# A transformer block on eight cores: fifteen filler products taken out of TensorE's queue

## Chip, cores and metric

The kernel runs on 8 cores of one Trainium2 chip, four on each of its two dies. All eight run the same program on different data and exchange nothing. The metric is the device time of the slowest core in microseconds (us). The engines are TensorE (PE in the rows, with its weight loads as PEld), VectorE (DVE), ScalarE (ACT), GpSimd (POOL) and SyncE (SP), which here issues the transfers.

## What is computed

One block of a diffusion transformer with modulation from a condition vector: layer norm, linear attention with rotary embedding and a gate, a residual, then layer norm and a gated feed-forward part whose weights are rounded to three values. Batch 2, 2048 tokens of 256 numbers. Cut to what matters:

```python
h = _layernorm(x) * (1 + ca) + sa
q = elu(apply_rope(h @ Wq.T + bq)) + 1.0      # 16 heads of 16
k = elu(apply_rope(h @ Wk.T + bk)) + 1.0
v = h @ Wv.T + bv
g = sigmoid(h @ Wg.T + bg)
# over chunks of 64 tokens, S and Z carried along:
S = S + einsum('bhtd,bhte->bhde', ki, vi); Z = Z + ki.sum(axis=2)
num = einsum('bhtd,bhde->bhte', qi, S)
den = einsum('bhtd,bhd->bht', qi, Z)[..., None] + 1e-06
out = gi * num / den
x = x + ga * (out @ Wo.T + bo)
h = _layernorm(x) * (1 + cb) + sb
x = x + gb * ((silu(h @ wu.T) * (h @ wg.T)) @ wd.T)   # wu, wg, wd: three values each
```

## The kernel before, in words

Each core owns 512 tokens of one batch, as two groups of 256 (two tiles of 128 tokens each). For the attention state it also projects keys and values of the tokens ahead of its own, up to six more groups; where there are fewer, a factor of zero takes their place, so every core does the same work. Group 6 and 7 in the code are the core's own, `i` = 0 and 1 in what follows the projections.

Each engine has one queue, and its order is written out by hand at the end of the engine's block. Engines meet in semaphores alone: `wait_ge(name, n)` holds the engine's queue until the count is reached. There is no scheduler. The part around the change is the way from the attention numerators to the feed-forward part:

- `numerator(i)` (L1270) ends the numerators and denominators of group `i` in PSUM. VectorE's `gate_num` (L874 to L878) and `divide` (L886) make the attention output `o` of them.
- `turn_output(i, s)` waits for both halves of `o` (`o_made`) and transposes tile `s` in two instructions (L1130, a product with the identity `ident`, which lies in `small`). ScalarE's `attention_rows` (L564) copies the result to `o_t`.
- `sum_kv(1)` (L1229) sums keys and values of the second group; VectorE's `mask_state` (L861) reads the result.
- `project_output(i, s)` (L1295) waits for the copies and multiplies by the output weights. VectorE's `residual` (L894 to L901) adds the input and takes the statistics.
- `turn_norm(0, s)` (L1308) transposes the normalised rows that VectorE's `normalise_second` (L906, printed as `k_pre`, whose memory they share) made. `modulate` runs on ScalarE (L572, L575) and on VectorE (L913 to L917), and VectorE's `modulate_low` (L922) gives the last operand of `up_gate(0, 0)` (L1330, L1331), the first products of the feed-forward part. From there on TensorE has the products of two groups: 16 to an `up_gate`.
- VectorE's queue also holds `ternary(n)` (L852), a 128x1024 cut of a weight to three values, between these steps.

Filler products stand in TensorE's queue at two kinds of places. At the start of the kernel they lie between the first turns. Later ones lie behind the numerators: `fill_masked` and `fill_copied`, which differ only in what they wait for. All go through `fill` (L1073), a full 128x128x128 fp32 product of the constant `mean_mat` with itself into a corner of bank 2 that nothing reads. An fp32 product leaves two records in the trace, a transpose one.

Of the kernel before, what the change touches and what calls it, by code (L numbers as in the profile page):

```python
# [82 lines left out]
def block_kernel(nc, x, small_t, rope_t, w_mod_a, w_mod_t2, w_mod_b, w_k, w_v, w_qg, b_attn, w_out, b_out, w_up, w_gate, w_down,  # L83
                 mask_t, out):
    ctx = ExitStack()
    with ctx:
# [983 lines left out]
        def _(pe):  # L1070
            def fill(start=False):

                nc.tensor.matmul(bank[2][:, 3 * P:4 * P], mean_mat[:], mean_mat[:], start=start, stop=True, skip_group_check=True)  # L1073
# [10 lines left out]
            def fill_masked():  # L1084

                pe.wait_ge(pre_masked, 1)
                fill()

            def fill_copied():

                pe.wait_ge(o_copied, TILES)
                fill()
# [96 lines left out]
            def project_half(kind, g):  # L1189

                n = HALF[kind, g]
                pe.wait_ge(*((wv_hi_made, DC) if kind == "v" else (wqg_hi_made, DC)))
                if n:
                    pe.wait_ge(half_read, n)
                project(g, V if kind == "v" else G, by_tile(VALUE), half_projected, (wv_lo_made, DC) if kind == "v" else (wqg_lo_made, DC))
# [65 lines left out]
            def numerator(i):  # L1261

                pe.wait_ge(pre_masked, 1)
                for s in range(TILES):
                    for h in range(DC):
                        for u in range(2):
                            f = slice(QF * u, QF * (u + 1))
                            for c in range(2):
                                toks = slice((2 * s + c) * CS, (2 * s + c + 1) * CS)
                                last = nc.tensor.matmul(ps_num[u][CS * c:CS * (c + 1), DC * s + h], q_t[f, i, h, toks],  # L1270
                                                        pre_state[f, h], start=False, stop=True, skip_group_check=True)
                last.then_inc(num_made, 1)

            def turn_output(i, s):

                pe.wait_ge(o_made, 2 * (i + 1))
                if i == 0:
                    pe.wait_ge(pre_masked, 1)
                    pe.wait_ge(h32_made, GROUPS)
                    pe.wait_ge(q_copied, 1)  # L1280
                else:
                    pe.wait_ge(*((num_gated, 2 * OG) if s else (half_read, len(HALVES))))
                turn_tile(ps_o[i][s], o[:, i, s]).then_inc(o_turned, 1)
# [129 lines left out]
            numerator_states(0)  # L1413
            numerator(0)
            project_half("v", 7)
            fill_masked()
            fill_masked()
            fill_masked()
            fill_masked()
            turn_output(0, 0)  # L1420
            fill_masked()
            turn_output(0, 1)
            sum_kv(1)
            project_output(0, 0)
# [2 lines left out]
            project_half("g", 7)  # L1427
            numerator_states(1)
            numerator(1)
            fill_copied()  # L1430
            fill_copied()
            fill_copied()
            fill_copied()
            fill_copied()
            fill_copied()
            fill_copied()
            fill_copied()
            fill_copied()
            turn_output(1, 0)
            fill_copied()  # L1440
            turn_output(1, 1)
            turn_norm(0, 0)
            turn_norm(0, 1)
# [70 lines left out]
```

## Time and profile before

| what | value |
| --- | --- |
| time, median of 3 runs | 95.69 us (95.38 to 96.02) |
| profiled execution, its own time | 95.26 us |
| span of its slowest core (core 2) | 93.5 us |
| spans of the eight cores | 92.7 to 93.5 us |
| busy: TensorE, VectorE, ScalarE, GpSimd | 84.2, 76.3, 61.2, 55.4 us |

The time of a run is that of the slowest core and lies some 1.8 us above the longest span, as a span goes from the first to the last instruction only. A chain of waits is read backwards from the last instruction: each step names what released it, or the instruction before it on its engine. A row of a timeline gives start, duration, engine, line, operation, output and input, how many instructions are merged, and in brackets how long the engine was idle before and what ended that. A row of stretches gives from and to, the length, the busy us of TensorE, its loads, VectorE, ScalarE and GpSimd (each with its number of instructions), the granted clock of TensorE as a share of full speed, the share of the DMA engines and GB/s. Durations of merged rows overlap by the pipeline's depth; the distance of two starts is the better measure of pace.

### The profile page before, as it was taken

To read this page: it belongs to the slowest core of one execution; us is meant where nothing else is said; L and a number is where in the kernel's file an instruction comes from. 1 tells how busy PE (TensorE), PEld (TensorE's weight loads), DVE (VectorE), ACT (ScalarE), POOL (GpSimd) and SP (SyncE) were. 2 spreads that over 40 slices of the span, in tenths; PEclk is the share of its full clock that TensorE was granted. 3 is DMA by queue.
4 is the path that set the end of the run, shared out by engine and by line. 5 is a ranking of instruction groups with operands and counts; after the bars stand their busy time and mean duration, and the time that the engine had idled before them with its cause. 6 is when DMAs were issued, how large, how long until landed. Compare 5 with 4: busy or idle time off the path is not lost.

```text
span 93.5 us, 2457 instructions; the slowest of 8 cores (92.7 to 93.5 us)
## 1 busy us (share of the span) xinstructions
PE 84.2 (90%) x938; PEld 72.9 (78%) x938; DVE 76.3 (82%) x195; ACT 61.2 (65%) x108; POOL 55.4 (59%) x64
## 2 busy tenths in 40 slices
PE   3308999899999999999999999999989999999960
PEld 3208996776888988888988897889968988888850
DVE  0195997999999999999879999999999775990560
ACT  5126284999899899999979847250764875964000
POOL 7233033599689859939898990685003148598420
PEclk9999999999999999999999999999999999999999
DMA  2979999999999300000000000000000000000033
GB/s 22 295 92 330 286 323 331 355 354 316 330 340 316 129 0 0 0 0 7 0 0 7 4 0 0 7 0 11 0 0 0 0 0 7 0 0 0 0 106 118
DMA packets 4419, 9.54 MB, mean 102 GB/s; under 512 B 436, under 2 KB 2100, under 8 KB 4024
## 3 DMA queue, kind: packets, MB, share of 16 engines
q1 hardware_dynamic: 4408, 9.40, 32.0%
q8 instruction: 7, 0.11, 0.5%
q14 instruction: 4, 0.03, 0.1%
HBM read 8.87 MB, written 0.52 MB: 101 GB/s over the span
## 4 chain that ended last, share of the span: by engine, by line
PE 81%; DVE 8%; DMA 4%; issue 2%; POOL 1%; ACT 1%; DVEq 0%
PE bank L1161 27%; PE bank L1330 8%; PE bank L1331 8%; PE bank L1130 7%; PE bank L1073 7%; PE bank L1174 5%; PE bank L1350 4%; PE bank L1348 4%; DMA x_sb<-in_x 4%; PE bank L1208 4%; PE bank L1105 2%; PE bank L1295 2%; DVE stats L687 2%; PE bank L1258 1%; PE bank L1229 1%
## 5 line engine op out<-in xcount | busy, mean ns | idle before, releaser
L356 POOL TENSOR_TENSOR turned<-turned 128x512 f32<-128x512 f32 x10 | 14.8, 1490 | 0.9 <-DVE turned L716 0.8
L1330 PE MATMUL bank<-n_hi,w 128*128 128x256 f16 x64 | 14.1, 272 | 0.3 <-DVE n_lo L922 0.3
L1331 PE MATMUL bank<-n_lo,w 128*128 128x256 f16 x64 | 14.1, 273 | 0.0
L362 POOL TENSOR_TENSOR n_lo<-o,n_hi 128x512 f16<-128x512 f32 x7 | 8.8, 1261 | 6.5 <-DVE n_hi L702 6.5
L1073 PE MATMUL bank<-mean_mat 128*128 128x128 f32 x66 | 11.2, 328 | 1.5 <-POOL mean_mat L332 1.5
L397 POOL TENSOR_TENSOR wa<-n 128x512 f16<-128x512 f32 x7 | 9.1, 1322 | 5.3 <-ACT n L588 5.3
L716 DVE TENSOR_TENSOR turned<-bank,rope 128x1024 f32<-128x1024 f32 x10 | 12.1, 1215 | 0.3
L1161 PE MATMUL bank<-wa_hi,n_hi 128*128 128x256 f16 x80 | 12.0, 273 | 0.0
L1161 PE MATMUL bank<-wa_hi,n_lo 128*128 128x256 f16 x80 | 12.0, 273 | 0.0
L1161 PE MATMUL bank<-wa_lo,n_hi 128*128 128x256 f16 x80 | 12.0, 273 | 0.0
L1073 PEld LDWEIGHTS bank<-mean_mat 128*128 128x128 f32 x66 | 10.3, 241 | 1.6 <-POOL mean_mat L332 1.5
L347 POOL TENSOR_TENSOR rstd<-var_s,minus_half 128x4 f32<-128x4 f32 (+1 forms) x5 | 5.1, 1012 | 8.5 <-DVE var_s L696 8.2
L557 ACT ACTIVATE n<-x_sb,offset,rstd 128x256 f32<-128x256 f32 x16 | 8.5, 592 | 1.7 <-POOL offset L350 1.7
L687 DVE BATCH_NORM_STATS2 stats<-x_sb 128x6 f32<-128x256 f32 x16 | 6.0, 414 | 4.2 <-DMA x_sb<-in_x 4.2
L1130 PE MATMUL bank<-small,n 128*128 128x128 f32 x32 | 5.5, 313 | 4.2 <-ACT n L557 4.2
L1161 PEld LDWEIGHTS bank<-wa_hi,n_hi 128*128 128x128 f16 x80 | 7.5, 100 | 1.9 <-issue 1.0
L1161 PEld LDWEIGHTS bank<-wa_hi,n_lo 128*128 128x128 f16 x80 | 7.7, 98 | 1.0
L1161 PEld LDWEIGHTS bank<-wa_lo,n_hi 128*128 128x128 f16 x80 | 7.8, 98 | 0.9
L583 ACT ACTIVATE n<-bank,silu_scale 128x512 f32<-128x512 f32 x8 | 5.5, 688 | 4.5 <-PE bank L1331 4.5
L852 DVE SCALAR_TENSOR_TENSOR w<-wf,thr,w 128x1024 f16<-128x1024 f32 x6 | 8.4, 1408 | 0.0
L1130 PEld LDWEIGHTS bank<-small,n 128*128 128x128 f32 x32 | 4.1, 159 | 5.1 <-issue 4.9
L1174 PE MATMUL bank<-bias_a,pick 128*128 128x256 f16 x40 | 7.7, 273 | 0.2 <-DVE bias_a L800 0.2
(127 smaller groups left out, 199.3 us busy)
## 6 DMA issues: line engine op xcount, KB each, us to landing
x_sb<-in_x SPq DMA_DIRECT2D x8, 256.0 KB, 7.6
wf<-in_w_up SPq DMA_DIRECT2D x1, 1024.0 KB, 13.3
wf<-in_w_down SPq DMA_DIRECT2D x1, 1024.0 KB, 15.4
wf<-in_w_gate SPq DMA_DIRECT2D x1, 1024.0 KB, 18.6
wmod_t<-in_w_mod_a SPq DMA_DIRECT2D x2, 256.0 KB, 6.5
wa<-in_w_qg SPq DMA_DIRECT2D x1, 512.0 KB, 8.5
wmod<-in_w_mod_b SPq DMA_DIRECT2D x1, 512.0 KB, 9.2
wmod_t<-in_w_mod_t SPq DMA_DIRECT2D x1, 512.0 KB, 16.5
```

What stands on the lines that cost most here:

```text
L356: nc.gpsimd.tensor_tensor(pairs(rot[:, u % 2]), pairs(rot[:, u % 2]), pairs(neg[:, u % 2])[:, :, ::-1], ALU.add)\
L362: nc.gpsimd.tensor_tensor(n1_lo[:, ORDER[k]], h32[:, k % 2], n1_hi[:, ORDER[k]], ALU.subtract).then_inc(n1_lo_made, 1)
L397: nc.gpsimd.tensor_tensor(hid_lo[:, i, 2 * p:2 * p + 2], hid[:, p], hid_hi[:, i, 2 * p:2 * p + 2], ALU.subtract)\
L557: nc.scalar.activation(n1[:, t], x_sb[:, t], ACT.Identity, scale=rstd[:, m:m + 1], bias=offset[:, m:m + 1])\
L716: nc.vector.tensor_tensor(turned[:, u % 2].rearrange("p n (s h f) -> p n s h f", s=TILES, f=DK), heads(ps[:, :]).unsqueeze(1).broadcast_to ...
L852: nc.vector.scalar_tensor_tensor(w3_cut[n], wf_cut[n], thr[:, m:m + 1], w3_cut[n], ALU.is_gt, ALU.mult).then_inc(cut_made[n], 1)
L1073: nc.tensor.matmul(bank[2][:, 3 * P:4 * P], mean_mat[:], mean_mat[:], start=start, stop=True, skip_group_check=True)
L1130: last = nc.tensor.transpose(dst[:, c], src[:, c * P:(c + 1) * P], ident)
L1161: last = nc.tensor.matmul(dst[:, s], n[:, g, c, s * P:(s + 1) * P], w[:, c, cols], start=start and s == 0 and c == 0, stop=stop and c == D ...
L1174: last = nc.tensor.matmul(dst[:, s], pick[:, row], bias_a[:, n], start=False, stop=True, skip_group_check=True)
L1330: nc.tensor.matmul(dst[:, e], w[:, c, ee], h2_hi[:, i, c], start=c == 0, stop=False)
L1331: last = nc.tensor.matmul(dst[:, e], w[:, c, ee], h2_lo[:, i, c], start=False, stop=c == DC - 1)
```

## The change

Fifteen calls are taken out of TensorE's written order: four fillers ahead of `turn_output(0, 0)`, one between it and `turn_output(0, 1)`, nine ahead of `turn_output(1, 0)`, and one between it and `turn_output(1, 1)`. The fillers at the start of the kernel stay. Nothing else is touched.

```diff
@@ -1413,12 +1413,7 @@
             numerator_states(0)
             numerator(0)
             project_half("v", 7)
-            fill_masked()
-            fill_masked()
-            fill_masked()
-            fill_masked()
             turn_output(0, 0)
-            fill_masked()
             turn_output(0, 1)
             sum_kv(1)
             project_output(0, 0)
@@ -1427,17 +1422,7 @@
             project_half("g", 7)
             numerator_states(1)
             numerator(1)
-            fill_copied()
-            fill_copied()
-            fill_copied()
-            fill_copied()
-            fill_copied()
-            fill_copied()
-            fill_copied()
-            fill_copied()
-            fill_copied()
             turn_output(1, 0)
-            fill_copied()
             turn_output(1, 1)
             turn_norm(0, 0)
             turn_norm(0, 1)
```

TensorE's queue at the first place, behind the value projection of group 7 (L1161, L1174), with the removed rows marked; here a product is one row entry, whatever records it leaves:

```order
 L1161 MATMUL bank<-wa_hi,n_lo 128x256 x4
 L1174 MATMUL bank<-bias_a,pick 128x256 x2
-L1073 MATMUL bank<-mean_mat 128x128 x4
-L1130 MATMUL bank<-small,o 128x128 x2
-L1073 MATMUL bank<-mean_mat 128x128
-L1130 MATMUL bank<-small,o 128x128 x2
+L1130 MATMUL bank<-small,o 128x128 x4
 L1229 MATMUL bank<-v_ext,k_own 64x68 x16
 L1295 MATMUL bank<-wo_scaled,o_t 128x256 x4
```

The four turns of `o` now stand together, directly behind the bias products of the projection.

The second place, behind the numerators of the second group (L1258, L1270):

```order
 L1258 MATMUL bank<-state,q_t 64x68 x16
 L1270 MATMUL bank<-pre_state,q_t 64x68 x16
-L1073 MATMUL bank<-mean_mat 128x128 x9
-L1130 MATMUL bank<-small,o 128x128 x2
-L1073 MATMUL bank<-mean_mat 128x128
-L1130 MATMUL bank<-small,o 128x128 x2
+L1130 MATMUL bank<-small,o 128x128 x4
 L1308 MATMUL bank<-small,k_pre 128x128 x4
 L1295 MATMUL bank<-wo_scaled,o_t 128x256 x4
```

The turns of `o` and of the normalised rows are now eight in a row, directly behind the numerators. The queues of VectorE, ScalarE, GpSimd and SyncE are the same as before.

## Rows read from the trace of the kernel before

**Rows 1.** The page of core 2: its span, and the chain's shares by engine.
```profile
span 93.5 us, 2457 instructions; the slowest of 8 cores (92.7 to 93.5 us)
...
PE 81%; DVE 8%; DMA 4%; issue 2%; POOL 1%; ACT 1%; DVEq 0%
```

**Rows 2.** Spans and mean granted clock, by core.
```profile
core 2: 93.5 us, clock 1.000
core 3: 92.7 us, clock 1.000
```

**Rows 3.** Chain of waits, core 2, 55 to 69 us: start, duration, what.
```profile
55.88 0.89 PE bank L1073 x8
...
56.81 0.44 PE bank L1130 x2
...
63.45 0.17 DVE den L874
...
65.15 0.73 DVE k_pre L906 x2
65.88 1.19 DVE w L852
67.08 0.47 DVE turned L913
...
68.23 0.43 DVE n_lo L922
```

**Rows 4.** Timeline of TensorE, and one weight load, core 2, 58 to 69 us.
```profile
58.25 2.06 PE L1295 MATMUL bank<-wo_scaled,o_t 128*128 128x256 f32 x8
...
63.31 2.27 PE L1073 MATMUL bank<-mean_mat 128*128 128x128 f32 x18
65.43 0.38 PE L1130 MATMUL bank<-small,o 128*128 128x128 f32 x2
...
66.53 1.89 PE L1295 MATMUL bank<-wo_scaled,o_t 128*128 128x256 f32 x8
68.71 0.28 PE L1330 MATMUL bank<-n_hi,w 128*128 128x256 f16 x1 [0.30 <-DVE n_lo L922]
...
59.18 0.73 PEld L1295 LDWEIGHTS bank<-wo_scaled,o_t 128*128 128x128 f32 x4 [0.20 <-ACT o_t L564]
```

**Rows 5.** Timeline of VectorE, core 2, at both places.
```profile
57.28 1.27 DVE L852 SCALAR_TENSOR_TENSOR w<-wf,thr,w 128x1024 f16<-128x1024 f32 x1
58.48 0.43 DVE L861 TENSOR_TENSOR kv_m<-bank,mask 128x272 f32<-128x272 f32 x1
...
64.55 0.69 DVE L886 TENSOR_TENSOR o<-gated,rden 128x256 f32<-128x256 f32 x2
```

**Rows 6.** Timeline of ScalarE, core 2, the copies of `o_t`.
```profile
58.76 0.37 ACT L564 ACTIVATE o_t<-bank 128x256 f32<-128x256 f32 x1
...
65.85 0.83 ACT L564 ACTIVATE o_t<-bank 128x256 f32<-128x256 f32 x2 [2.93 <-PE bank L1130]
```

**Rows 7.** Timeline of TensorE at the start: core 2, then core 6.
```profile
7.33 1.09 PE L1130 MATMUL bank<-small,n 128*128 128x128 f32 x4 [4.19 <-ACT n L557]
8.22 3.19 PE L1073 MATMUL bank<-mean_mat 128*128 128x128 f32 x14
11.21 1.06 PE L1130 MATMUL bank<-small,n 128*128 128x128 f32 x4
12.06 2.21 PE L1073 MATMUL bank<-mean_mat 128*128 128x128 f32 x16
...
6.57 1.09 PE L1130 MATMUL bank<-small,n 128*128 128x128 f32 x4 [3.42 <-ACT n L557]
7.45 2.77 PE L1073 MATMUL bank<-mean_mat 128*128 128x128 f32 x14
```

**Rows 8.** The end: core 7's last product; busy us by engine, clock of cores 7, 2.
```profile
89.40 0.27 PE L1350 MATMUL bank<-w,wa 128*128 128x256 f16 x1
...
91.50:92.90 1.40, 0.00 (x0) 0.00 (x0) 0.00 (x0) 0.00 (x0) 0.00 (x0) 0.77 0.23 82
...
90.40:93.40 3.00, 0.03 (x1) 0.00 (x0) 0.85 (x2) 0.00 (x0) 0.00 (x0) 1.00 0.50 174
```

## The prediction

> **What bounds the kernel now.** I read the page first. The span is 93.5 us on core 2, and the chain that ended last is TensorE for 81% of it and VectorE for 8% [rows 1]. So TensorE is the bound, except in short pieces, and a removed TensorE instruction is worth its time only where it lies on the chain. The cores do not end together: core 2 takes 93.5 us and core 3 takes 92.7, so 0.8 us of delay on core 3 would not yet be seen [rows 2].
>
> Then I read the chain in order of time around the two places of the change. At the first, the four filler products (eight records, since one fp32 product leaves two) are in the chain from 55.88 for 0.89 us, and the turn of the attention output starts at 56.81 [rows 3]. At the second, no filler is in the chain. From 63.45 it runs through VectorE alone: the denominators, the quotients, the second normalisation, one ternary cut (L852, 1.19 us), and the modulation down to `n_lo` at L922, which starts at 68.23 for 0.43 us. At 68.71 TensorE starts `up_gate(0, 0)` [rows 3]. The TensorE timeline shows the other side: the nine fillers start at 63.31, the first turn at 65.43, the output projection at 66.53, and ahead of the first L1330 product TensorE stood idle 0.30 us for L922 [rows 4].
>
> **The change, part by part.** It removes 15 filler products and moves no work; each is a full fp32 product of `mean_mat` with itself into a corner of bank 2 that nobody reads. Eight records take 0.89 us, so a record is 0.111 us and a filler 0.22 us [rows 3]. Together that is 15 x 0.22 = 3.3 us of TensorE time. The question is how much of it covers a wait that is there anyway.
>
> First place, four fillers ahead of `turn_output(0, 0)`. They fill 55.88 to 56.77. The turn cannot start before VectorE has written `o`, and the chain starts it at 56.81, 0.04 after the fillers' end [rows 3]. Without them TensorE waits 0.93 us instead of working, and the gain is 0.04 at most, since the turn followed `o` directly.
>
> First place, the fifth filler, between the two turns. It holds the second turn, and all behind it, back by 0.22 us. What is next in TensorE's queue is `sum_kv(1)` and `project_output(0, 0)`, which could start up to 0.22 earlier than the 58.25 of now. But `project_output(0, 1)` then waits for ScalarE: its weight load at 59.18 was already released by the copy of the second half of `o_t` [rows 4], and ScalarE makes that copy from 58.76 to 59.13, behind an exponential in its own queue [rows 6]. So the 0.22 us becomes a longer wait ahead of 59.18. The other reader, `mask_state(1, 0)` on VectorE, sits at 58.48 directly behind the cut that ran from 57.28 for 1.27 us [rows 5], so it does not start earlier either. I take 0 for this part, with -0.22 as the bound if both covers were absent.
>
> Second place, nine fillers ahead of `turn_output(1, 0)`. They start at 63.31 and the turn starts at 65.43. VectorE writes the second half of `o` from 64.55 in two instructions of 0.69 us, the first overlapping the second, so it is done about 64.55 + 0.69 = 65.24 [rows 5]. With the 0.05 us that the first place shows between such a release and the turn, the turn could start at 65.29, 0.14 us earlier. The tenth filler goes too, so `turn_output(1, 1)` and `turn_norm` come 0.14 + 0.22 = 0.36 us earlier, and ScalarE's copies, now at 65.85 [rows 6], follow them.
>
> Who waits for that? On TensorE, eight turns at 0.11 us take it from 65.29 to 66.17, and the projection, which now runs from 66.53 to 68.41 (68.71 less the idle 0.30), then ends at 66.17 + 1.88 = 68.05. Behind it stands `up_gate(0, 0)`, whose wait for L922 ends at 68.71 [rows 4]. That instruction's time is set by VectorE's queue, which has no hole from the denominators to L922 that a turn could shorten: the 128x1024 cut from 65.88 holds VectorE until 67.07, the modulation follows at 67.08, and the turned rows it reads were finished before (the projection behind them in TensorE's queue had begun at 66.53) [rows 3, 4]. So the 0.36 us only lengthens TensorE's wait from 0.30 to 0.66 us. If VectorE had instead been waiting for the turns, the gain would be 0.36. I take 0.
>
> **Sum.** 3.3 us of work removed, all replaced by waits: 0.93 and 0.22 at the first place; at the second, the waits are 65.29 - 63.4 = 1.9 us (VectorE starts on the finished numerator at 63.45 [rows 3]) and the 0.36 us added ahead of 68.71. The path moves by 0, with -0.04 - 0.22 - 0.36 = -0.6 us as the bound from below. The profiled execution took 95.26 us, 1.8 more than its span; that is 0.43 below the median of 95.69, so I make the forecast against the median: 95.7 us.
>
> **What the fillers may have been buying.** From the start of the kernel one can read both levels of TensorE's clock. On core 2, TensorE's first turns begin at 7.33 after an idle stretch of 4.19 us, and 14 filler records start at 8.22 and end where the next turns begin, at 11.21: 0.214 us a record, the 1.2 GHz level; the 16 records from 12.06 take about 2.1 us, 0.13 on average, so within them the pace changes to the 0.111 us of the 2.4 GHz level, at about 12.8 [rows 3, 7]. (The granted clock printed for these slices is 1.00; the durations say otherwise.) The low level thus lasted 5.5 us of work on core 2. On core 6 work begins at 6.57 and the 14 records from 7.45 take 2.77 us, which at 0.214 and 0.111 puts the change near 9.8: 3.2 us [rows 7].
>
> The trace of before never leaves TensorE idle for 1.9 us in the middle. The nearest rows are at the end. On core 7 the last product starts at 89.40; from 91.50 to 92.90 the granted clock is 0.77, which is 2 x 0.23 x 1.4 = 0.64 us at half, so it fell near 92.3, 2.6 us after the last product. On core 2, 3.0 us with almost no product ran at 1.00 throughout [rows 8]. An idle stretch of 2.6 us can bring the fall and one of 3.0 need not. The new one is 1.9 us, shorter than both, and ended by turns.
>
> The Trainium skill ("TensorE: Matmul & The Clock Gate", Part 4, on the transpose) says that transposes do not count as TensorE being busy in the way that products do. By that rule the fillers are more than cover here. No row of this trace isolates turns, so none shows whether it holds. Counted as a mechanism of this kernel, without any page: if turns are as good as nothing, the stretch without products goes from 63.4 to 66.17, or 2.8 us, just over core 7's 2.6; if they are work, it is 1.9.
>
> **The rivals.** *The clock falls at the second place* (the other side). It would fall while the turns or the projection run, near 66 to 67.5. While it is low TensorE does half its work, and by the start of the kernel it stays low for 3.2 to 5.5 us. That costs 1.6 to 2.75 us of TensorE time, of which the wait of 0.66 us ahead of 68.71 absorbs its part: +0.9 to +2.1 us. I lean to the lower end, because the fall would come into work that is already going on, while both rows count from a start after idleness. From there to the end TensorE is the chain, so a loss goes through in full. It decides only if it happens on a core that ends last. For it: the 2.8 us if turns do not count. Against it: 1.9 us is well under the shortest idle stretch that was followed by a fall. On core 2 or 5 it gives 95.7 + 0.9 = 96.6, and up to 97.8. *The clock falls only on cores that end early*: core 3 has 0.8 us of room [rows 2], so +0.9 there gives +0.1, or 95.8. *The waits are not covered*: the -0.6 us of the bound, 95.1. For it speaks only that core 2's covers are thin at the first place; against it, the ends of the waits in rows 3 to 6 name VectorE and ScalarE. That the change does nothing at all cannot be: the order of TensorE's work shows the fillers gone.
>
> **Chances.** No fall and covered waits, 0.52, at 95.7 (own range 95.3 to 96.0, the spread of the runs of before). A fall on early cores only, 0.12, at 95.8. A fall on a core that ends last, 0.30, from 96.6. Uncovered waits, 0.06, at 95.1. The range reaches from 95.2 to 96.9: it leaves out most of the last case and the upper third of the third. About 1% (0.96 us) is what a measurement of this kernel can tell from no change. Faster by that needs more than the bound of -0.6 gives, so 0.03; slower by that is four fifths of the third case, 0.24; within it the rest, 0.73.
>
> **What would show it.** In the profile of the changed kernel, TensorE should be idle about 0.9 us before the first turn of `o` and 1.9 us before the second, both ended by VectorE's L886, and about 0.66 us before the first L1330, ended by L922; VectorE's pieces from the denominators to L922 should keep their distances. TensorE's busy time should fall by about 3.3 us. Records of L1330 and L1331 at 0.11 us apart right behind 68.7 mean that the clock stayed; 0.21 apart for some microseconds, with a granted clock below 1.00 in that stretch, mean that it fell, and then the forecast is wrong if the core in question ends last. If L922 itself comes earlier, my reading of VectorE's queue is wrong.

## The result, and the profile after

| | before | changed |
| --- | --- | --- |
| time, median of 20 runs each | 95.75 us | 96.16 us |
| ratio, 95% interval | | 1.0055 (1.0035 to 1.0074) |
| profiled execution, its own time | 95.26 us | 97.11 us |
| spans of its eight cores | 92.7 to 93.5 us | 93.4 to 95.3 us |

The kernel became 0.4 us slower. In some executions, of the kernel before too, two or more cores of one die show a clock near 0.85 and the time is over 10 us longer; the counts of cores below leave these executions out, and the ratios leave out every one that is over 1.5% above the fastest of its kernel. The profiled execution is the longest of the 20 of the changed kernel, so its stages are read here and not its total; its core 0 also began late (its last numerator product is over at 64.10, against 63.38 on core 2 of before).

The page of the slowest core, core 0: the span, TensorE's share, the granted clock in 40 slices, and the chain's shares.

```profile
span 95.3 us, 2397 instructions; the slowest of 8 cores (93.4 to 95.3 us)
...
PE 83.0 (87%) x908; PEld 70.9 (74%) x908; DVE 76.3 (80%) x195; ACT 60.9 (64%) x108; POOL 55.3 (58%) x64
...
PEclk9999999999999999999999999999669999999998
...
PE 66%; DVE 16%; DMA 8%; issue 4%; ACT 2%; SPq 1%; DVEq 0%
```

The chain of waits of the same core, near its start:

```profile
2.12 7.48 DMA wmod_t<-in_w_mod_a
```

Thirty records fewer (15 products), and two slices in the middle, 29 and 30 of 40, in which the clock is well below its full level. On the page of before all 40 slices are at 9. VectorE's and the DMA's shares of the chain have doubled against [rows 1], but that is not the change: on core 0 the chain begins with this weight transfer of 7.48 us and then runs on VectorE until about 17.6 us, far ahead of the two places. Now spans and mean granted clock by core:

```profile
core 0: 95.3 us, clock 0.979
core 1: 93.4 us, clock 0.978
core 2: 93.7 us, clock 0.982
core 3: 94.4 us, clock 0.982
core 4: 93.6 us, clock 0.977
core 5: 93.5 us, clock 1.000
core 6: 94.3 us, clock 0.982
core 7: 93.4 us, clock 0.982
```

Seven of eight cores have lost about 2% of their clock; core 5 has not. To set it beside the others is the cleanest comparison there is, same program and same execution. In what follows a core "fell" when its clock went to half in the middle of the kernel, and the "hole" is TensorE's idle stretch ahead of the first turn of the second group. TensorE's timeline on core 5 from the numerators on:

```profile
62.50 0.65 PE L1270 MATMUL bank<-pre_state,q_t 64*64 64x68 f32 x32
65.06 0.66 PE L1130 MATMUL bank<-small,o 128*128 128x128 f32 x4 [1.91 <-DVE o L886]
65.55 0.60 PE L1308 MATMUL bank<-small,k_pre 128*128 128x128 f32 x4
66.06 1.97 PE L1295 MATMUL bank<-wo_scaled,o_t 128*128 128x256 f32 x8
68.48 0.28 PE L1330 MATMUL bank<-n_hi,w 128*128 128x256 f16 x1 [0.45 <-DVE n_lo L922]
```

This is the forecast's picture: 1.91 us idle until VectorE's L886, turns at 0.11 us, a wait for L922, and 68.48 - 63.15 = 5.33 us from the end of the numerators to L1330, as on core 2 of before (68.71 - 63.38). Only the wait for L922 is 0.45 us and not 0.66. TensorE's busy time on core 5 is 80.7 us, against 84.4 on the same core of before. On core 2 of the same execution it went otherwise:

```profile
61.92 0.65 PE L1270 MATMUL bank<-pre_state,q_t 64*64 64x68 f32 x32
64.47 1.06 PE L1130 MATMUL bank<-small,o 128*128 128x128 f32 x4 [1.91 <-DVE o L886]
65.33 1.06 PE L1308 MATMUL bank<-small,k_pre 128*128 128x128 f32 x4
66.18 2.79 PE L1295 MATMUL bank<-wo_scaled,o_t 128*128 128x256 f32 x8
```

The hole is the same 1.91 us. But from the first turn of `o` to the first L1308, which is 0.49 us on core 5, it takes 65.33 - 64.47 = 0.86 here, close to the 1.2 GHz level. Core 2's first L1330 is at 68.81, 6.24 us behind its numerators instead of 5.33. On core 7 the windows show how soon the clock fell (columns as in [rows 8]):

```profile
62.10:64.00 1.90, 0.00 (x1) 0.01 (x1) 1.84 (x9) 0.00 (x0) 0.96 (x1) 1.00 0.01 4
64.00:64.40 0.40, 0.40 (x4) 0.40 (x5) 0.40 (x2) 0.00 (x0) 0.00 (x0) 1.00 0.00 0
64.40:66.00 1.60, 1.60 (x9) 1.51 (x8) 1.60 (x3) 1.06 (x3) 0.00 (x0) 0.51 0.00 0
66.00:67.80 1.80, 1.80 (x6) 1.44 (x5) 1.71 (x5) 1.75 (x3) 0.00 (x0) 0.50 0.03 9
67.80:70.00 2.20, 2.20 (x19) 1.86 (x19) 1.88 (x7) 0.75 (x2) 0.61 (x2) 0.99 0.00 0
```

An idle 1.9 us, 0.4 us of turns at the full level, then about 3.4 us at half while TensorE was busy throughout. On core 0 the low level came later, over the projection and the first feed-forward products:

```profile
67.01 3.30 PE L1295 MATMUL bank<-wo_scaled,o_t 128*128 128x256 f32 x8
70.11 0.42 PE L1330 MATMUL bank<-n_hi,w 128*128 128x256 f16 x1
70.32 0.42 PE L1331 MATMUL bank<-n_lo,w 128*128 128x256 f16 x1
...
71.04 0.27 PE L1331 MATMUL bank<-n_lo,w 128*128 128x256 f16 x1
71.15 0.27 PE L1330 MATMUL bank<-n_hi,w 128*128 128x256 f16 x1
```

The projection takes 3.10 us from start to start where core 5 needs 2.42, its wait included, and the first L1330 and L1331 stand 0.21 us apart, later ones 0.11. From the end of the numerators to TensorE's last record core 5 takes 27.05 us and the cores that fell 27.9 to 28.1, except core 3 with 28.7 (below). So a fall costs TensorE 0.9 to 1.05 us in this stretch.

Over the 20 runs, 79 of 160 core executions have a mean granted clock below 0.985, which the fall at the end of the kernel [rows 8] alone does not reach (0.99 or more in every counted execution of the kernel before). Their spans are 93.99 us on average, those of the other 81 93.37, no longer than the 93.5 of the kernel before beside the experiments below. In 18 of the 20 runs the slowest core is one that fell. The difference of the spans, 0.62 us, is smaller than the 0.9 to 1.05. In the two profiles with holes of 1.91 us (this one and that of e1 below) the cores that fell had ended their numerators earlier, by 0.44 and 0.28 us on average, which is about what is missing; whether that is more than chance, two profiles do not show.

### The profile page after: what moved, and what is told of

Same layout as the page of the kernel before. It is cut to its first block, busy times and chain, and to the rows that moved or that the text cites. A ratio compares the mean times of both kernels' runs of the same rounds, so it can differ in the third digit from the quotient of the medians.

```text
span 95.3 us, 2397 instructions; the slowest of 8 cores (93.4 to 95.3 us)
## 1 busy us (share of the span) xinstructions
PE 83.0 (87%) x908; PEld 70.9 (74%) x908; DVE 76.3 (80%) x195; ACT 60.9 (64%) x108; POOL 55.3 (58%) x64
## 4 chain that ended last, share of the span: by engine, by line
PE 66%; DVE 16%; DMA 8%; issue 4%; ACT 2%; SPq 1%; DVEq 0%
PE bank L1161 22%; DMA wmod_t<-in_w_mod_a 8%; PE bank L1330 8%; PE bank L1331 7%; PE bank L1295 6%; PE bank L1130 5%; PE bank L1174 4%; PE bank L1350 4%; PE bank L1348 4%; DVE turned L716 2%; DVE stats L687 2%; DVE o L886 2%; DVE q_own L745 2%; PE bank L1208 1%; DVE k_pre L737 1%
## 5 line engine op out<-in xcount | busy, mean ns | idle before, releaser
L1330 PE MATMUL bank<-n_hi,w 128*128 128x256 f16 x64 | 14.5, 277 | 0.0
L1331 PE MATMUL bank<-n_lo,w 128*128 128x256 f16 x64 | 14.4, 276 | 0.0
L1161 PE MATMUL bank<-wa_hi,n_hi 128*128 128x256 f16 x80 | 12.0, 273 | 0.0
L1161 PE MATMUL bank<-wa_hi,n_lo 128*128 128x256 f16 x80 | 12.0, 273 | 0.0
L1161 PE MATMUL bank<-wa_lo,n_hi 128*128 128x256 f16 x80 | 12.0, 273 | 0.0
L1161 PEld LDWEIGHTS bank<-wa_hi,n_hi 128*128 128x128 f16 x80 | 7.5, 100 | 1.9 <-issue 1.0
L1073 PE MATMUL bank<-mean_mat 128*128 128x128 f32 x36 | 7.3, 382 | 1.5 <-POOL mean_mat L332 1.5
L1174 PE MATMUL bank<-bias_a,pick 128*128 128x256 f16 x40 | 7.6, 273 | 1.0 <-DVE bias_a L800 1.0
L1161 PEld LDWEIGHTS bank<-wa_lo,n_hi 128*128 128x128 f16 x80 | 7.8, 98 | 0.9
L1161 PEld LDWEIGHTS bank<-wa_hi,n_lo 128*128 128x128 f16 x80 | 7.8, 98 | 1.0
L929 DVE SCALAR_TENSOR_TENSOR n<-n,bank 128x512 f32<-128x512 f32 x8 | 5.5, 685 | 3.3 <-PE bank L1331 2.5
L1073 PEld LDWEIGHTS bank<-mean_mat 128*128 128x128 f32 x36 | 7.0, 294 | 1.5 <-POOL mean_mat L332 1.5
```

The costliest lines, as they stand in the source:

```text
L1161: last = nc.tensor.matmul(dst[:, s], n[:, g, c, s * P:(s + 1) * P], w[:, c, cols], start=start and s == 0 and c == 0, stop=stop and c == D ...
L1174: last = nc.tensor.matmul(dst[:, s], pick[:, row], bias_a[:, n], start=False, stop=True, skip_group_check=True)
L1330: nc.tensor.matmul(dst[:, e], w[:, c, ee], h2_hi[:, i, c], start=c == 0, stop=False)
L1331: last = nc.tensor.matmul(dst[:, e], w[:, c, ee], h2_lo[:, i, c], start=False, stop=c == DC - 1)
```

## Experiments

Each was timed beside the kernel before on the same chip. "Fell" counts core executions with a mean granted clock below 0.985; the kernel before has none, in 584 core executions beside these experiments. The hole is given for a core without the delay on VectorE that is described under e5.

| kernel | hole, us | fell | ratio to before (95%) |
| --- | --- | --- | --- |
| changed | 1.91 | 79 of 160 | 1.0055 (1.0035 to 1.0074) |
| e1_first_only | 1.91 | 39 of 72 | 1.0061 (1.0027 to 1.0094) |
| e2_second_only | none | 0 of 88 | 1.0000 (0.9969 to 1.0032) |
| e3_turns_fill | none | 0 of 88 | 1.0019 (0.9982 to 1.0055) |
| e4_half | 0.82 | 0 of 88 | 1.0016 (0.9982 to 1.0050) |
| e5_two_left | 1.27 | 7 of 96 | 1.0008 (0.9964 to 1.0053) |
| e9_one_left | 1.49 | 1 of 64 | 1.0023 (0.9983 to 1.0063) |
| e6_quarters_fill | none | 0 of 96 | 1.0066 (1.0034 to 1.0098) |
| e7_long_filled | none | 0 of 40 | 1.0101 (1.0044 to 1.0157) |
| e8_long_hole | 3.08 | 41 of 48 | 1.0236 (1.0186 to 1.0286) |
| c1_cut_moved | none | 0 of 40 | 1.0110 (1.0056 to 1.0165) |
| c2_four_cut_moved | 0.82 | 0 of 96 | 1.0071 (1.0037 to 1.0104) |

### Which of the two places: e1_first_only, e2_second_only

Against the kernel before, e1 takes out only the ten fillers of the second place, e2 only the five of the first.

```diff
...
-            fill_copied()
             turn_output(1, 0)
-            fill_copied()
             turn_output(1, 1)
```

```diff
...
-            fill_masked()
             turn_output(0, 0)
-            fill_masked()
             turn_output(0, 1)
```

The first is e1, where the dots stand for eight more `fill_copied()`; the second is e2, where they stand for three more `fill_masked()`.

> The five fillers of the first place are kept, the ten of the second are out. Theory (the loss is the fall of TensorE's clock in the idle stretch of 1.9 us behind the second numerators): the same loss as the full change, +0.3 to +0.6 us on the median, about half of the cores with a mean granted clock of 0.975 to 0.982, each of these 0.6 to 0.9 us longer than its neighbours. Rival (the loss comes from the first place, or needs both): no more than +0.1 us and clocks of 1.00.

> The ten fillers of the second place are kept, the five of the first are out. Theory (second place): every core at 1.00, time within 0.1 us of before; TensorE idle about 0.93 us ahead of the first turn of the attention output, and the stretch from the last numerator product to the first L1330 stays 5.33 us. Rival (an idle stretch of 0.93 us is enough for the clock, or the first place's fillers cover something): some cores below 0.99 or +0.2 us or more.

e1 has the whole loss and e2 none of it. In e2, core 1, the first turns wait, and nothing comes later for it:

```profile
57.35 0.66 PE L1130 MATMUL bank<-small,o 128*128 128x128 f32 x4 [0.94 <-DVE o L886]
58.00 0.70 PE L1229 MATMUL bank<-v_ext,k_own 64*64 64x68 f32 x32
58.63 2.21 PE L1295 MATMUL bank<-wo_scaled,o_t 128*128 128x256 f32 x8
...
59.72 0.73 PEld L1295 LDWEIGHTS bank<-wo_scaled,o_t 128*128 128x128 f32 x4 [0.35 <-ACT o_t L564]
```

The 0.94 us is the 0.93 of the forecast, and the projection's eight records now stretch over 2.21 us instead of the 2.06 of [rows 4]: it starts earlier and then waits for ScalarE's copy (0.35 us ahead of the loads at 59.72, against 0.20 in [rows 4]). So the first place's fillers covered a wait and bought nothing.

### Do turns count: e3_turns_fill

```diff
+            def fill_turns():
+                for _ in range(2):
+                    nc.tensor.transpose(bank[2][:, 3 * P:4 * P], mean_mat[:], ident)
...
-                fill()
+                fill_turns()
```

The exchange in the last two lines is made in `fill_masked` and in `fill_copied` alike.

> All 15 later fillers stay at their places, but each is now two transposes of a constant (0.11 us each, 0.22 us together) instead of one fp32 product, so TensorE's time is filled as before with no products in it. If transposes count as work for the clock: time as before, all cores at 1.00. If they count for little, as the page on the clock gate says: the clock falls as in the full change or on more cores, +0.4 to +0.9 us, with no idle stretch in TensorE's timeline.

No core fell. Core 1 of e3, where the hole would be:

```profile
64.22 2.19 PE L1087 MATMUL bank<-small,mean_mat 128*128 128x128 f32 x18
66.25 0.39 PE L1135 MATMUL bank<-small,o 128*128 128x128 f32 x2
```

From the numerators to the projection, some 3 us, TensorE does nothing but transposes, and 88 of 88 core executions keep their clock. For fp32 transposes here, the statement of the Trainium skill that the prediction weighed ("TensorE: Matmul & The Clock Gate", Part 4: transposes do not count as busy in the way that products do) is not what the chip showed: they held the full level. Whether they would also raise the clock from the low level, no run here shows. The longer stretch of 2.8 us "without products" was a false measure; the 1.9 us of idleness was the true one.

### How long a hole: e4_half, e5_two_left, e9_one_left

Each is the changed kernel with some calls put back: four in e4, two in e5, one in e9.

```diff
+            fill_copied()
             turn_output(1, 0)
```

> Of the 15 later fillers only four stay, directly ahead of the first turn of the second group, so the idle stretch there is about 1.0 us instead of 1.9. Theory (the length of the stretch decides): few or no cores fall, time within 0.15 us of before. Rival (any hole there is enough): about as many cores fall as with the full change, +0.4 us.

> Two of the 15 later fillers stay, directly ahead of the first turn of the second group, so TensorE is idle there for about 1.5 us (1.9 with none, 1.0 with four). If the clock's fall needs nearly the whole stretch: 0 to a tenth of the cores fall and the time is within 0.15 us of before. If any idle much above 1.0 us is enough: a quarter to a half of the cores fall, +0.3 to +0.4 us.

> One of the 15 later fillers stays, directly ahead of the first turn of the second group: TensorE idle there for about 1.7 us. With none (1.9 us) 79 of 160 cores fell, with two (1.5 us) 3 of 64. Expected between the two: a tenth to a third of the cores, time +0.1 to +0.3 us. If the fall came from something else than the length of the hole (the turns or the waits themselves), the share would be near one half, as with none.

The first turns of the second group in e4 and in e9, both on core 1:

```profile
65.54 0.66 PE L1130 MATMUL bank<-small,o 128*128 128x128 f32 x4 [0.82 <-DVE o L886]
...
65.21 0.66 PE L1130 MATMUL bank<-small,o 128*128 128x128 f32 x4 [1.49 <-DVE o L886]
```

The expected holes of 1.0, 1.5 and 1.7 us were estimates; the rows give 0.82, 1.27 and 1.49. At these, 0, 7 and 1 cores fell. e9 missed its expectation of a tenth to a third: at 1.49 us there is almost nothing, at 1.91 half the cores fall. The few that fell in e5 had, as far as the record shows, something else. Core 1 of e5, the only one with a fall in its profile, TensorE first and then VectorE:

```profile
62.15 0.71 PE L1073 MATMUL bank<-mean_mat 128*128 128x128 f32 x4
64.93 0.92 PE L1130 MATMUL bank<-small,o 128*128 128x128 f32 x4 [2.06 <-DVE o L886]
...
61.90 1.29 DVE L822 TENSOR_SCALAR cb_scale<-mods 128x2 f32<-128x2 f32 x1
63.10 0.16 DVE L874 TENSOR_SCALAR den<-bank 128x16 f32<-128x16 f32 x1
```

Here a VectorE instruction that takes 0.17 us elsewhere took 1.29, so `o` came 0.8 us late and the hole was 2.06 us, not 1.27. The seven fallen spans of e5 average 95.03 us against 93.50 for the rest: 1.5 us more, which is this 0.8 and a fall together, so it is likely that most or all of the seven were such cores. Only one was profiled. Another core of the same execution had the same delay and a hole of 2.06 us, and kept its clock. The one core of e9 that fell has a span of 95.3 us against 93.5 for the rest, so it was probably such a core too. Two more cores of e9 fell beyond the 64 counted, with spans of 95.0 and 93.9 us, the second hardly longer than the rest. So falls at an undelayed 1.27 or 1.49 us are rare, and not excluded. For the time, the ratio of e5 says too little: the median of its 12 runs is 96.37 us, against 95.89 for the kernel before beside it.

### Do small products count: e6_quarters_fill

The numerator products ahead of the hole use only a 64x64 quarter of the array. If they counted for little, the stretch of little work would be 1.1 us longer than the hole, and that could explain why 1.9 us was enough.

```diff
             def fill_copied():
                 pe.wait_ge(o_copied, TILES)
-                fill()
+                for n in range(7):
+                    u, c = n % 4 // 2, n % 2
+                    f = slice(QF * u, QF * (u + 1))
+                    nc.tensor.matmul(bank[2 - 2 * u][CS * c:CS * (c + 1), 3 * P:3 * P + QW], mean_mat[f, CS * c:CS * (c + 1)],
+                                     mean_mat[f, 0:QW], start=True, stop=True, skip_group_check=True)
```

> As before, but each of the ten fillers of the second place is seven fp32 products on a 64x64 quarter of the array (the shape of the numerator products that stand directly ahead, some 0.03 us each) instead of one full product; TensorE's timeline has no hole. Theory A (only idleness counts): no core falls, time within 0.1 us of before. Theory B (quarter products count for little, which is why an idle stretch of 1.9 us behind 1.1 us of them was enough): cores fall with no idle stretch, half of them or more, +0.4 to +0.9 us.

No core fell in 96, so theory B is out: quarter products keep the clock. The time did not stay, though, and neither theory had that. Core 2 of e6:

```profile
63.53 2.30 PE L1095 MATMUL bank<-mean_mat 64*64 64x68 f32 x126
65.77 0.44 PE L1134 MATMUL bank<-small,o 128*128 128x128 f32 x2
66.14 0.33 PE L1095 MATMUL bank<-mean_mat 64*64 64x68 f32 x2
67.06 0.45 PE L1095 MATMUL bank<-mean_mat 64*64 64x68 f32 x12 [0.59 <-issue]
```

With sixty more products in TensorE's queue there is a pause of 0.59 us for which the profile names no releaser, in the middle of a filler, and it lies between the two turns, on the path. Seven of the eight cores have a pause there, of three lengths. What the pause is was not tried.

### The price, and a longer hole: e7_long_filled, e8_long_hole

Both move one VectorE cut ahead of the division, which makes the stretch ahead of the turns 1.2 us longer. e7 fills all of it, with 14 fillers ahead of `turn_output(1, 0)`; e8 has none of the later fillers.

```diff
             gate_num(1, 1)
+            ternary(3)
             divide(1, 0)
...
             normalise_second(0, 1)
-            ternary(3)
```

> The kernel before with VectorE's cut ternary(3), 1.2 us, moved ahead of the division that the turns wait for, and five more fillers there, so that the longer stretch ahead of the turns (about 3.1 us) is filled. TensorE's turns and projection come 1.2 us later and now end last ahead of the first L1330, at about 5.9 us from the last numerator product instead of 5.33: +0.5 us, all cores at 1.00. It is the control for e8.

> e7 with none of its 20 later fillers: TensorE is idle for about 3.1 us instead of 1.9. Theory (the longer the hole, the surer the fall): nearly all cores fall, not half of them. Price: the low level lasts 3.4 us whenever it comes, which is 1.7 us of TensorE time; in the changed kernel a wait of 0.66 us absorbed part and 0.9 was left; here the projection ends last, nothing behind it absorbs anything, so a core on which the clock is low over busy work loses up to 1.7 us against e7, and one on which part of the low stretch falls into the hole less. Time +0.8 to +1.5 us over e7. Rival (the price is fixed at 0.9, or only the first few tenths of the hole matter): half of the cores and +0.4 us over e7.

With a hole of 3.08 us, 41 of 48 cores fell. Core 1 of the profiled execution is one of the seven that did not: it had the same hole, with 5.94 us from the numerators to L1330 and all of it at the full level. The others that were low once have 7.28 to 7.57, so 1.3 to 1.6 us more, where the changed kernel lost 0.9 to 1.05. That is the expected direction: the projection, not VectorE, is last here, and nothing behind it absorbs the loss. Core 2 was low for twice as long, in the hole first:

```profile
62.90:65.00 2.10, 0.00 (x0) 0.00 (x0) 2.10 (x7) 0.00 (x0) 0.90 (x1) 1.00 0.02 4
65.00:65.90 0.90, 0.00 (x0) 0.00 (x0) 0.90 (x4) 0.00 (x0) 0.00 (x0) 0.51 0.00 0
65.90:71.80 5.90, 5.89 (x20) 4.81 (x21) 3.82 (x12) 3.03 (x5) 0.55 (x1) 0.50 0.01 3
71.90:75.00 3.10, 3.10 (x31) 2.80 (x29) 1.99 (x6) 1.37 (x2) 0.55 (x1) 1.00 0.00 0
```

It needed 8.26 us from the numerators to L1330, and its span is the longest of that execution, 96.2 us. On the medians e8 is 98.03 - 96.91 = 1.1 us over e7, near the middle of the expected 0.8 to 1.5. e7 itself is 1.0 us over the kernel before, not 0.5: the numerators to L1330 take 6.18 us (expected 5.9), which explains 0.85 us. The expectation had left out what the fillers themselves cost there: e8, which has none, needs 5.94 on the core that kept its clock. That 0.24 us is missing from the 1.1 us between the medians, if they are to show the price of the falls.

### Is VectorE the bound ahead of L1330: c1_cut_moved, c2_four_cut_moved

```diff
             normalise_second(0, 1)
-            ternary(3)
             modulate(0)
...
             residual(1, 1)
+            ternary(3)
             silu_gate(0, 0)
```

c1 is the kernel before with this edit, c2 has in addition only four later fillers, all ahead of `turn_output(1, 0)`.

> The kernel before with one change on VectorE alone: the cut ternary(3), 1.2 us, goes from ahead of the second modulation to behind the statistics of the second residual. If VectorE's queue really sets the start of the first feed-forward product (L1330), that start comes earlier until TensorE's own projection ends, 0.3 us: 5.0 us from the last numerator product instead of 5.33, and the time falls by 0.3 us. If it does not, or a later wait takes it back: no change.

> Four of the later fillers stay (ahead of the first turn of the second group), and the cut is moved as in c1. The turns and the projection then end 0.36 us earlier than before and VectorE does not hold the first L1330 back: it starts about 0.66 us earlier, 4.7 us from the last numerator product, no core's clock falls, and the time is 0.5 to 0.7 us below before. Rival: the moved cut delays a gating product or up_gate(0, 2) and half of it is given back, -0.3 us.

The first half held: L1330 starts 5.07 us behind the numerators in c1 and 4.77 in c2, against 5.33. So VectorE's queue did set that start, and with the cut out of the way the earlier turns are worth 0.3 us there. The rest did not: from L1330 to TensorE's last record both take 22.96 us where the kernel before takes 21.72. The new wait is in c1's chain on core 0, two `up_gate`s later:

```profile
72.21 0.56 DVE n L929
72.77 0.04 issue
72.81 0.42 DVE k_pre L906
73.22 0.04 issue
73.27 0.76 PE bank L1308 x4
```

TensorE stood still 0.92 us for the normalised rows of the second group, which the cut now delays. The cut only changed which product waits for it, and c1 and c2 are 1.1% and 0.7% slower than the kernel before, where the expectations had them faster. Neither version beats the kernel before, and no other tried does.

## Why the prediction was right, and where it was wrong

The time is inside the range, and the change is within 1%, the case that was given 0.73. But the way there was not the forecast one: the forecast of no change rested on a clock that would stay, and that the time came out so near is in part luck, because the price of the falls reached the slowest core only in part.

**No fall and covered waits (0.52, the forecast): wrong at the clock.** The step that failed is "the new one is 1.9 us, shorter than both, and ended by turns", and from it that TensorE would keep its level. In its place: half of the cores fell at 1.91 us. The bound came from the only fall that the trace of before held, 2.6 us behind core 7's last product [rows 8]. One fall at one moment says that 2.6 us can be enough; it does not say that less is safe. The other row, 3.0 us at full clock on core 2, already showed that the same idleness can go either way, as e8's cores did later (41 of 48 fell).

**Covered waits: right.** The holes are 0.94 and 1.91 us, both ended by L886; e2 is level with before; and on the core that kept its clock the stretch to L1330 is 5.33 us to the hundredth. One size was off: the wait for L922 is 0.45 us, not 0.66, as the turns and the projection together took some 0.2 us longer than the sum of their parts: 1.00 instead of 0.88, and 1.97 instead of 1.88.

**The price of a fall: right at its lower end.** 0.9 to 1.05 us on a core was measured; 0.9 to 2.1 was given, with the lower end preferred. The low level lasted 3.4 us, near the 3.2 that core 6's start had shown, not core 2's 5.5. The agreement is in part luck, though: half of 3.4 us less the measured wait of 0.45 would be 1.25 us, and less was lost. At the full level the turns and the projection took 0.2 us longer than the sum of their parts; it is likely, but not shown, that these gaps absorbed the difference.

**The rivals.** The fall on a core that ends last (0.30, from 96.6 us) is the mechanism that occurred, and in 18 of 20 runs the slowest core had fallen. The term that was mis-sized is what it does to the kernel: +0.9 was added to the slowest core as if every fall came on top of it. But only every second core falls, and the slowest of eight is picked anew in each run from cores that differ by 0.8 us without any fall [rows 2]. The median rose by 0.41. An estimate from the spans of the kernel before beside the experiments fits: 0.62 us added to each core with a chance of 79 in 160 moves the median of the slowest by 0.42 us, 0.95 us added so by 0.65. The case between the two, some cores fall and the maximum moves by part of the price, had no chance of its own.

**The turns as no work: wrong.** This was the reason that the prediction gave for a fall, a stretch of 2.8 us without products. In e3 that stretch holds nothing but turns and no core fell, so it is the 1.9 us of idleness that brought the falls.

## What to carry to other kernels

Fillers over a wait may be free and still hold the clock: before taking them out, ask how long the engine would then be idle, and test it by putting them back one or two at a time. Here four of fifteen were as good as all (e4), since a hole of 0.8 us was harmless and one of 1.9 us was not. A loss that hits single cores by chance shows in the mean granted clock of each core long before it shows in the time of the slowest of eight.

## What was not expected of the hardware

The share of cores that fall climbs steeply between holes of 1.49 us (1 of 64) and 1.91 us (79 of 160), and is not complete even at 3.08 us (41 of 48). The low level can begin well after the hole is over, on busy work: in the changed kernel 0.1 us (core 2) to 1.5 us (core 0) after the first turn had started, for 3.4 us each time. What decides which core falls, and when, stays open. Transposes and quarter products held the clock as full products did. A VectorE instruction on 128x2 numbers (L822) took 1.28 to 1.30 us instead of 0.17 on 7 of the 104 profiled cores, in five of the thirteen kernels, e7 with all holes filled among them; on core 3 of the changed kernel it adds 0.8 us to the fall, which is why that core takes 28.7 us. Its cause was not tried.
